# A grouped feed-forward kernel: VectorE waits for the adds, and short blocks gather two tiles

### What does this kernel compute?

```python
# x: (128, 64, 256) float32, so T = 8192 tokens of D = 256; E = 8 experts, F = 1024
out = einsum('bsi,io->bso', x * ys, weight) * d          # modulation by the condition
logits = out @ wr.T
vals, idx = top_k(logits, 2)
gating = softmax(of the two chosen)                      # 0 elsewhere
cap = 2560                                               # tokens of one expert at most
dispatch = token ids of each expert, in order, up to cap
xg = out[dispatch]                                       # gather
h = gelu(einsum('ecd,edf->ecf', xg, w1) + b1)            # tanh form
y = einsum('ecf,efd->ecd', h, w2) + b2
ffn = segment_sum(y * gate, dispatch)                    # scatter with add
return x + ffn
```

### What does the change do?

Three things change. GpSimd no longer waits for the landing of its adds at the end of its round: it waits for those of block b - 1 ahead of the adds of b, and VectorE waits on the landing itself before it writes the first `y` tile. A short block issues two gathers in place of three. And the third gather counts on a semaphore of its own, `gathered_third`, so that TensorE must know how many long blocks there were: the plan grows from 19 to 37 words, and TensorE loads three words at each expert's start where it loaded one. VectorE copies the gates when the transposes are done, not when the gathers are.

```diff
...
             all_three = eng.value_load(plan[0:1, bass.ds(e, 1)], min_val=0)
             before = all_three // 256
             return before, before + all_three % 16 + LONG_LEAST, before + all_three // 16 % 16 + LEAST
+
+
+        def long_plan_of(eng, e):
+
+            all_three = eng.value_load(plan[0:1, bass.ds(e, 1)], min_val=0)
+            longs = eng.value_load(plan[0:1, bass.ds(e + 2 * (E + 1), 1)], min_val=LONG_LEAST)
+            shorts = eng.value_load(plan[0:1, bass.ds(e + 3 * (E + 1), 1)], min_val=0)
+            return longs, shorts, all_three % 16 + LONG_LEAST, all_three // 256 + all_three // 16 % 16 + LEAST
 
         def all_blocks(eng, less=0):
 
...
                 block_ids = ids[:, bass.ds(tile, subs)]
                 pool.tensor_copy(gather_ids[:, 0:subs], block_ids)
                 if subs < SUBS:
-                    pool.tensor_copy(gather_ids[:, subs:], spare_row[:, :])
                     pool.tensor_copy(ids_ring[:, bass.ds((k % 4) * SUBS + subs, 1)], spare_row[:, :])
                 pool.tensor_copy(ids_ring[:, bass.ds((k % 4) * SUBS, subs)], block_ids).then_inc(gather_listed, 1)
 
-
             def gather(sets=SETS, subs=SUBS):
-                for s in range(SUBS):
-                    n = P if s < subs else FEW_ROWS
+                for s in range(subs):
                     pool.indirect_dma_start(
-                        xg[0:n, s, :], None, hidden[0:PAD + sets * TS * P, :],
-                        bass.IndirectOffsetOnAxis(gather_ids[0:n, s:s + 1], axis=0),
-                    ).then_inc(gathered, 16)
+                        xg[:, s, :], None, hidden[0:PAD + sets * TS * P, :],
+                        bass.IndirectOffsetOnAxis(gather_ids[:, s:s + 1], axis=0),
+                    ).then_inc(gathered if s < SHORT else gathered_third, 16)
+
 
             def adds(b, subs=SUBS):
+                if not isinstance(b, int) or b > 0:
+                    pool.wait_ge(added, b * (16 * SUBS))
+                    pool.sem_inc(pool_paced)
                 pool.tensor_copy(add_ids[:, :], ids_ring[:, bass.ds((b % 4) * SUBS, SUBS)]).then_inc(add_listed, 1)
                 pool.wait_ge(add_listed, b + 1)
                 pool.sem_inc(pool_paced)
...
                         out, bass.IndirectOffsetOnAxis(add_ids[0:n, s:s + 1], axis=0),
                         y[s][0:n, :], None, compute_op=ALU.add,
                     ).then_inc(added, 16)
-                pool.wait_ge(added, b * (16 * SUBS) + 16 * SUBS)
-                pool.sem_inc(y_free, SUBS)
 
             def next_block(k, tile, sets=SETS, subs=SUBS):
                 pool.wait_ge(t_done, k)
...
                 pool.sem_inc(pool_paced)
                 gather(sets, subs)
 
-            pool.sem_inc(y_free, 1)
             pool.wait_ge(early_ready, 1)
             list_block(0, 0)
             pool.wait_ge(pad_zero, 16 * (PAD // P))
...
 
             TURN = 3
 
-            def one_block(u, u_next, b, weights=None, subs=SUBS, subs_next=SUBS):
+            def one_block(u, u_next, b, longs, weights=None, subs=SUBS, subs_next=SUBS):
 
                 bank_read(b, 0)
                 first_product(u, 2, subs)
...
                     if f == 3:
                         pe.wait_ge(y_read, b * SUBS + SUBS)
                     if f - 3 == TURN and u_next is not None:
-                        pe.wait_ge(gathered, b * (16 * SUBS) + 32 * SUBS)
+                        pe.wait_ge(gathered, b * (16 * SHORT) + 32 * SHORT)
+                        if subs_next == SUBS:
+                            pe.wait_ge(gathered_third, longs * 16 + 16)
                         transpose_block(subs_next)
                     chunk_split(b, f - 3)
                     second_product(u, f - 3, subs)
...
                 chunk_split(b, FC - 1)
                 second_product(u, FC - 1, subs)
 
-            pe.wait_ge(gathered, 16 * SUBS)
+            pe.wait_ge(gathered, 16 * SHORT)
+            pe.wait_ge(gathered_third, 16)
             pe.wait_ge(hid_lower, GROUPS)
             pe.wait_ge(hid_upper, GROUPS)
             transpose_block()
...
                 first_product(0, f)
             positions(SETS - 1)
 
-            def expert(u, e, start, short_at, end):
-                with pe.Fori(start, short_at - 1) as b:
-                    one_block(u, u, b)
-                one_block(u, u, short_at - 1, subs_next=SHORT)
+
+            def expert(u, e):
+                longs, shorts, n_long, end = long_plan_of(pe, e)
+                so_far = longs + n_long
+                with pe.Fori(longs, so_far - 1) as l:
+                    one_block(u, u, l + shorts, l + 1)
+                short_at = so_far + shorts
+                one_block(u, u, short_at - 1, so_far, subs_next=SHORT)
                 with pe.Fori(short_at, end - 1) as b:
-                    one_block(u, u, b, subs=SHORT, subs_next=SHORT)
-                if e is None:
-                    one_block(u, None, end - 1, subs=SHORT)
+                    one_block(u, u, b, so_far, subs=SHORT, subs_next=SHORT)
+                if isinstance(e, int):
+                    one_block(u, None, end - 1, so_far, subs=SHORT)
                 else:
-                    one_block(u, 1 - u, end - 1, PIECES * (e + 2), subs=SHORT)
+                    one_block(u, 1 - u, end - 1, so_far, PIECES * (e + 2), subs=SHORT)
 
             for b in range(EARLY):
-                one_block(0, 0, b)
+                one_block(0, 0, b, b + 1)
             pe.wait_ge(plan_ready, 1)
             _, _, end = plan_of(pe, 0)
             with pe.Fori(EARLY, end - 1) as b:
-                one_block(0, 0, b)
-            one_block(0, 1, end - 1, PIECES * 2)
+                one_block(0, 0, b, b + 1)
+            one_block(0, 1, end - 1, end, PIECES * 2)
             with pe.Fori(0, E // 2 - 1) as pair:
                 for u in (1, 0):
                     e = pair * 2 + (2 - u)
-                    start, short_at, end = plan_of(pe, e)
-                    expert(u, e, start, short_at, end)
-            start, short_at, end = plan_of(pe, E - 1)
-            expert(1, None, start, short_at, end)
+                    expert(u, e)
+            expert(1, E - 1)
 
         @block.scalar
         def _(act):
...
                 dve.wait_ge(plan_step, 7)
-                dve.tensor_reduce(before_e[:, :], sums_e[:, :, :], AX_X, ALU.add).then_inc(plan_step, 1)
+                dve.tensor_reduce(before_e[:, :, :], sums_e[:, :, :, :], AX_X, ALU.add).then_inc(plan_step, 1)
                 dve.wait_ge(plan_step, 8)
-                whole(dve.scalar_tensor_tensor, plan[:, 0:E + 1], before_e[:, :], 256.0, field_e[:, :], ALU.mult, ALU.add)
-                dve.scalar_tensor_tensor(plan_f[:, :], before_e[:, :], 256.0, field_e[:, :],
+                whole(dve.tensor_copy, plan[:, 2 * (E + 1):3 * (E + 1)], before_e[:, 1, :])
+                whole(dve.tensor_tensor, plan[:, 3 * (E + 1):4 * (E + 1)], before_e[:, 0, :], before_e[:, 1, :], ALU.subtract)
+                whole(dve.scalar_tensor_tensor, plan[:, 0:E + 1], before_e[:, 0, :], 256.0, field_e[:, :], ALU.mult, ALU.add)
+                dve.scalar_tensor_tensor(plan_f[:, :], before_e[:, 0, :], 256.0, field_e[:, :],
                                          ALU.mult, ALU.add).then_inc(plan_step, 1)
                 dve.wait_ge(plan_step, 9)
                 whole(dve.tensor_scalar, plan[:, E + 1:2 * (E + 1)], plan_f[:, :], -256.0 * LAG, None, ALU.add).then_inc(plan_ready, 1)
...
 
                 if not first:
                     dve.wait_ge(y_ready, b * SUBS - SUBS)
-                dve.wait_ge(gathered, b * (16 * SUBS) + 16 * SUBS)
+                dve.wait_ge(t_done, b + 1)
                 into = gates[:, bass.ds((b % 2) * (SUBS * E), SUBS * E)].rearrange("p (s e) -> p s e", e=E)
                 dve.tensor_copy(into, xg[:, :, GATE_AT:GATE_AT + E]).then_inc(meta_done, 1)
 
...
 
             def add_bias(e, b, s, subs):
 
-                dve.wait_ge(y_free, b * SUBS + 1)
+                if s == 0 and (not isinstance(b, int) or b > 0):
+                    dve.wait_ge(added, b * (16 * SUBS))
                 dve.wait_ge(y_done, b * 2 + max(s, 1))
                 dve.tensor_tensor(y[s][:, :], y_bank[s], b2_sb[:, bass.ds(e * D, D)],
                                   ALU.add).then_inc(y_read, signals(s, subs))
```

More of the change, by code:

```diff
@@ L126, in build @@
         count_e = sb("count_e", [P, 2, E])
-        blocks_e = sb("blocks_e", [P, E])
+        blocks_e = sb("blocks_e", [P, 2, E])
         field_e = sb("field_e", [P, E + 1])
-        sums_e = sb("sums_e", [P, E + 1, E])
-        before_e = sb("before_e", [P, E + 1])
-        plan = sb("plan", [P, 2 * (E + 1) + 1], I32)
+        sums_e = sb("sums_e", [P, 2, E + 1, E])
+        before_e = sb("before_e", [P, 2, E + 1])
+        plan = sb("plan", [P, 4 * (E + 1) + 1], I32)
         plan_f = sb("plan_f", [P, E + 1])
@@ L270, in build @@
         gathered = sem("gathered")
+        gathered_third = sem("gathered_third")
         t_done = sem("t_done")
```

(21 more changed lines are left out.)

### What did one profiled run look like?

How to read it: one execution, slowest core, us unless ns; L and a number is a source line. 1 busy time by engine, 2 the same in 40 slices (tenths; PEclk the granted TensorE clock), 3 DMA queues, 4 the chain that set the end, 5 groups by cost and what they waited for, 6 DMA issues and landing times.

```text
span 993.2 us, 20268 instructions
## 1 busy us (share of the span) xinstructions
PE 925.9 (93%) x6605; PEld 878.3 (88%) x6606; DVE 483.0 (49%) x1144; ACT 550.3 (55%) x1331; POOL 458.8 (46%) x519
## 2 busy tenths in 40 slices
PE   8999999999998998779999899889988999989993
PEld 5566899999988998779999899889988999989993
DVE  4588876544443544335444354435443644433442
ACT  6987645655553655446455465546554655545551
POOL 0000333364555555655455645455555545564543
PEclk9999999999998999999999899999998999999997
DMA  9665582435223242323422352234223232332232
GB/s 334 200 234 173 172 272 39 121 61 125 44 43 55 49 119 43 48 52 48 118 46 39 60 129 44 44 57 125 43 44 49 49 48 40 44 54 44 44 44 23
DMA packets 56738, 84.88 MB, mean 85 GB/s; under 512 B 7216, under 2 KB 45888, under 8 KB 56288
## 3 DMA queue, kind: packets, MB, share of 16 engines
q0 software_dynamic: 29360, 38.60, 24.8%
q1 hardware_dynamic: 25760, 44.87, 13.4%
q10 hardware_dynamic: 1552, 0.53, 0.2%
HBM read 54.05 MB, written 38.32 MB: 93 GB/s over the span
## 4 chain that ended last, share of the span: by engine, by line
PE 59%; issue 13%; POOL 12%; DMA 10%; POOLq 3%; ACT 2%; DVE 1%; DVEq 0%; ACTq 0%; SPq 0%
PE bank L574 8%; PE bank L575 8%; PE bank L576 8%; PE bank L587 8%; PE bank L588 8%; DMA out_rows<-sb_y,sb_add_ids 8%; PE bank L589 8%; POOL sb_xg L391 6%; PE bank L483 5%; POOL out_rows L404 4%; PE bank L564 2%; PE bank L531 2%; PE bank L496 2%; DMA sb_xg<-hidden,sb_gather_ids 1%; PE bank L498 1%
## 5 line engine op out<-in xcount | busy, mean ns | idle before, releaser
L762 ACT ACTIVATE sb_h_raw<-bank,sb_b_now 128x384 f32<-128x384 f32 (+1 forms) x416 | 223.2, 536 | 269.2 <-PE bank L576 259.4
L1130 DVE TENSOR_TENSOR sb_h_lo<-sb_h_raw,sb_h_hi 128x384 fp32r<-128x384 f32 (+1 forms) x416 | 212.8, 513 | 280.7 <-ACT sb_h_hi L762 271.9
L587 PE MATMUL bank<-sb_w_hi,sb_h_hi 128*128 128x256 f32 x1064 | 308.6, 290 | 0.1
L588 PE MATMUL bank<-sb_w_lo,sb_h_hi 128*128 128x256 f32 x1064 | 303.0, 285 | 0.0
L589 PE MATMUL bank<-sb_w_hi,sb_h_lo 128*128 128x256 f32 x1064 | 301.9, 284 | 0.0
L404 POOL DMA_INDIRECT out_rows<-sb_y,sb_add_ids x156 | 254.1, 1629 | 88.0 <-issue 69.5
L574 PE MATMUL bank<-sb_xt_hi,sb_w_hi 128*128 128x384 f32 (+1 forms) x832 | 265.1, 319 | 10.8 <-ACT sb_h_hi L762 6.2
L575 PE MATMUL bank<-sb_xt_lo,sb_w_hi 128*128 128x384 f32 (+1 forms) x832 | 261.9, 315 | 0.0
L576 PE MATMUL bank<-sb_xt_hi,sb_w_lo 128*128 128x384 f32 (+1 forms) x832 | 261.7, 315 | 0.0
L762 ACT ACTIVATE sb_h_hi<-bank,sb_b_now 128x384 fp32r<-128x384 f32 (+1 forms) x416 | 220.6, 530 | 0.0
L587 PEld LDWEIGHTS bank<-sb_w_hi,sb_h_hi 128*128 128x128 f32 x1064 | 204.2, 192 | 0.9 <-DVE sb_y L1151 0.6
(11 more groups left out here) (142 smaller groups left out, 624.2 us busy)
## 6 DMA issues: line engine op xcount, KB each, us to landing
sb_w_raw<-in_w SPq DMA_DIRECT2D x16, 1024.0 KB
hidden<-sb_rows SPq DMA_DIRECT2D x4, 2112.0 KB, 9.7
sb_x<-in_x_t SPq DMA_DIRECT2D x16, 512.0 KB, 4.8
out_rows<-in_x SPq DMA_DIRECT2D x16, 512.0 KB, 6.4
sb_xg<-hidden,sb_gather_ids POOLq DMA_INDIRECT x156
out_rows<-sb_y,sb_add_ids POOLq DMA_INDIRECT x156, 3.8
sb_b<-in_b SPq DMA_DIRECT2D x1, 1024.0 KB, 9.1
hidden<-sb_empty SPq DMA_DIRECT2D x4, 132.0 KB, 8.2
```

The source lines that it names most:

```text
L587: pe.matmul(y, hi, w_hi[u][:, cols], start=(f == 0 and s != 1), stop=False, skip_group_check=True)
L588: pe.matmul(y, hi, w_lo[u][:, cols], start=False, stop=False, skip_group_check=True)
L762: ins = act.activation(h[:, 0:subs * P], h_bank[f % H_BANKS][:, 0:subs * P], ACT.Gelu_apprx_tanh, bias=b1_now[u][:, f:f + 1])
L1130: dve.tensor_tensor(h_lo[f % RING][:, cols], h_raw[f % RING][:, cols], h_hi[f % RING][:, cols].bitcast(F32), ALU.subtract).then_inc(h_read ...
```

### How fast was the old version?

| what | before |
|---|---|
| median of 3 runs | 997.62 us |
| profiled execution: its time, its span | 995.12 us, 993.2 us |
| PE busy | 925.9 us (93%) |
| ACT busy | 550.3 us (55%) |
| DVE busy | 483.0 us (49%) |
| POOL busy | 458.8 us (46%) |
| blocks (gather instructions of L391, three for each) | 52 (156) |
| mean granted clock of TensorE | 0.977 |

### What was expected?

The prediction took TensorE as the bound, busy 93% of the span, with GpSimd's round the limit in short blocks. It summed 28 us of waits plus 11 of clock less 4 of plan loads to 35 us faster: 962 us, range 948 to 979.

### What happened to the run time?

The kernel now needs 4.9% less time.

The changed kernel takes 949.35 us (946.43 to 952.52, 4 runs) against 998.06 us for the kernel before in the same comparison: ratio 0.9512, 95% interval 0.9474 to 0.9550, which is 48.7 us less. The profiled execution took 952.52 us with a span of 950.4 us, the slowest of the four, so the two traces differ by 42.8 us only.

What follows compares the result with a forecast made beforehand.

Steps and rivals of the forecast that it cites:

- GpSimd's round falls from 15.1 to 10 or 11 us, below the matmuls of a short block, and the waits go: Short blocks: GpSimd's round drops under the estimated 12 us of matmuls, so TensorE's waits for gathers go.
- The landing is 3.6 us of the round: GpSimd's round in short blocks: standing still until the adds land takes 3.58 us, which the change removes.
- the 2.73 us that were read as TensorE's wait: Short blocks: TensorE was said to wait 2.73 us for the landing of the gather.
- 28 of the 35.3 us of waits go, the rest lies in the start: TensorE before its transposes: 28 us of gather waits go; the others lie in the start, where lists come late.
- 11 us of clock come back: TensorE, stretch with short blocks: granted clock 0.96 against 1.00 costs 13 us over seven experts, 11 counted as gain.
- The plan loads cost 0.6 us more at each of seven expert starts, 4 us: TensorE at expert starts: two more plan words add 0.6 us to a 1.67 us issue stop, 4 us in all.
- 4.9 us out of the round for both together: GpSimd's short-block round: landing about 3.6, third gather 1.2 and one copy 0.1 us leave the 15.1 us round.
- The rival, that VectorE would hold back its splits while it waits for the landing (about 1,003 us): VectorE, in order, delays hidden-chunk splits; TensorE waits for those, plus longer plan loads; slower by over 0.2%: 0.04.

Runs made afterwards that it cites:

- with five: The changed kernel with TensorE loading two further plan words, which nothing uses, at each expert's start: 955.19 us against 994.18 us, ratio 0.9601.

### Why was the prediction right, and which of its terms were off?

The forecast was 962 us (948 to 979), 35 us faster: 28 us of waits for gathers that go, 11 us of TensorE's clock that come back, and 4 us given back to longer plan loads. The time came out at 949.35 us, 48.7 us faster. The direction and the mechanism held, and the time lies in the range, but close to its lower end: the gain was under-sized by 14 us.

**The main cause** is GpSimd's standing still, in each round of a short block, until its adds had landed. (A round is GpSimd's work for one block: list, gathers, adds.) The round was then 15.2 us long, the matmuls of a short block take 12.46 us, and TensorE waited out the difference. With only this wait moved to VectorE the kernel took 949.75 us against 997.51 us, on the same chip where the whole change took 949.26 us. With the wait put back and the third gather still away it took 977.47 us against 994.18 us. With the wait put back only beside long blocks, whose matmuls take 17.70 us, it took 949.78 us against 994.18 us.

**"GpSimd's round falls from 15.1 to 10 or 11 us, below the matmuls of a short block, and the waits go": right.** A short block took 12.46 us, where 12 were estimated. The trace after shows rounds of 12.47 us with 1.98 us of waiting for gates in them. In the kernel with only the wait moved, 0.38 us of issue lay between the last add and the next list where nothing was waited for, so the changed round's own length is about 12.47 - 1.6 = 10.9 us. TensorE's waits for gathers went from 35.3 us to none.

**"The landing is 3.6 us of the round": too much.** The 3.58 us count from the start of an add, whose own instruction is 1.56 us of them. Moving the wait shortened the round from 15.16 to 12.32 us, 2.8 us. The third gather with its copy was worth about 1.4 us (12.32 against 10.9 us), where 1.3 were counted. In the same way the 2.73 us that were read as TensorE's wait are that gather's time from start to landing; TensorE stood idle for 3.40 us there.

**"28 of the 35.3 us of waits go, the rest lies in the start": wrong in the size.** None lay in the start. The first five intervals from the transposes of one block to those of the next took 93.5 us before and 93.8 us after, and all 35.3 us were in front of transposes that are made later, where the short blocks are. A list of the places of the 16 waits would have shown it.

**"11 us of clock come back": too low.** The same matmuls from the first short block to the end took 675.1 us before, and 662.3 and 658.9 us in two traces of the changed kernel: 12.8 and 16.2 us less, at a granted clock of 0.99 in place of 0.97. That is net of the clock that the two longer stops behind the jump lose.

**"The plan loads cost 0.6 us more at each of seven expert starts, 4 us": near in sum, wrong in the places.** The 1.67 us stop that it started from stands behind the jump back of the loop over pairs of experts, which only two of the seven starts have. At the five others the two further loads of TensorE cost nothing that the intervals show, 16.1 to 16.2 us with and without them over four of these. The two intervals behind the jump together are 43.7, 40.9 and 44.9 us in three traces with three loads and no waits for gathers, 37.0 and 38.7 us in two with one: 2 to 8 us, and 5.3 us between the means.

**The two parts of the change are not a sum.** The prediction took 4.9 us out of the round for both together, and did not ask what each was worth. All of the change but the moved wait saved 16.7 us while the wait stood, and nothing that shows once it was moved: then the round with the third gather is 12.3 us, already under the 12.46 us of the matmuls.

**The rival, that VectorE would hold back its splits while it waits for the landing (about 1,003 us), did not happen.** In the trace after, VectorE waits before it writes `y` in 51 places, 52.0 us in all, and each of these waits ends with TensorE, none with the adds.

The sum of the terms as the first trace has them is 32.6 us of idle and 12.8 us of clock, less 2.4 us by which the first transposes came later (112.9 against 110.5 us), 43 us; those two profiled executions are 42.8 us apart. With the second trace of the changed kernel it is 34.1 and 16.2 us less 2.1 us, 48.2 us, near to the 48.7 us of the medians. So against the forecast the idle time, net of the plan loads, gave 9 to 10 us more than 28 - 4, and the clock 2 to 5 us more than 11. The two traces of the same kernel differ by 2.9 us behind the jump and by 2.0 us in three short intervals of 13.1 us; why they do is open.

### What carries over to other kernels?

A wait for a DMA's landing is best put on the engine that reuses the buffer, where that engine comes to it after the landing anyhow, as VectorE does here. An issuing engine that stands still lengthens its round, and that costs where its round is longer than the bound engine's work for the same block. So compare the round with the work for each kind of block apart; the average here (POOL 46% busy) hides that short blocks were bound by GpSimd. When two cuts shorten one round, the gain ends where the round falls under the other engine's work, so the second cut may be worth nothing, and one that needs extra bookkeeping is best measured after the first. The time of a DMA from start to landing holds its own instruction; what a wait for it costs the round is only what lies behind that.

### What did the runs show of the hardware that was not expected?

- A register load on TensorE's queue cost nothing at an ordinary expert start (one or three loads: 16.1 to 16.2 us over the start), and 0.9 us for the fourth and fifth together (17.0 us). Behind the jump back of the outer loop each is seen in full: 1.40 to 2.04 us of issue in three traces with one, 2.67 to 3.29 us in four with three, 4.27 and 4.37 us with five.
- A stop there often cost more than itself. After the one of 3.09 us, matmuls of 384 columns took 0.32 us where 0.17 to 0.18 us is usual, from 425.50 to about 431.4 us, and the granted clock of the stretch from 418.0 to 436.7 us was 0.82. The Trainium skill, page "TensorE: Matmul & The Clock Gate", section "What's actually happening", has the array's clock at 1.2 GHz when idle or cold and at 2.4 GHz when busy; 0.32 against 0.17 us agrees with these two levels.
- The length of the stop does not by itself say whether the slower level follows. With three loads it followed seven of eight stops; with one load, one of six. The changed kernel in its second trace has a stop of 2.67 us with none behind it:

```profile
422.08 2.67 issue
424.75 0.43 PE bank L580
425.18 0.17 PE bank L581
```

And the kernel with only the wait moved, in its second trace, has one of 1.82 us and the slower level 0.8 us later:

```profile
626.19 1.82 issue
628.01 0.43 PE bank L573
628.45 0.17 PE bank L574
...
628.85 0.32 PE bank L573
```

- A wait that stands on VectorE for the landing of an indirect add, in place of GpSimd's, cost VectorE no time that the view of waits of the changed kernel shows, though there is only one set of `y` tiles.
